# One row for every node: edge-free nodes in fused tiles between the stages of a graph network

## The chip, the cores and the metric

The kernel runs on one core of one Trainium2 chip. The metric is the device time of one execution in microseconds, the median of several runs. A matmul runs on TensorE; VectorE, ScalarE and GpSimd work beside it, each through its own instructions in order, and they hand work to each other by semaphores. DMA queues move data between device memory and the core; "indirect" transfers, which GpSimd issues, pick or place rows by a list of indices.

## The reference

There are N = 10000 nodes with rows of D = 512 numbers, and E = 2500 edges, sorted by destination. Two networks follow each other, each with a residual and a layer norm:

```python
x = layernorm(x + attention(x))     # attention itself adds x
x = layernorm(x + conv(conv(x)) ...)

# attention: scores of q[src] and k[dst], softmax over the edges of one src,
values = segment_sum(att * v[dst], src); values = (values @ W1 + b1) @ W2 + b2
# graph convolution, twice:
self_term = node_vec[:, None] * (x @ W0)
neigh = segment_sum(edge_weight[:, None] * (x @ W1)[src], dst)
h = relu(self_term + neigh + b)
# the second network returns (h + x) * 0.5 before its residual and norm
```

Most nodes have no edge. For such a node the attention adds only a constant, and both neighbour sums are empty, so that its row goes through a norm, two dense products (W0 of either convolution) and a norm. A node that is a source has attention values. A node that is a destination has neighbour sums.

## The kernel before

Rows are worked on in tiles of T = 125: 80 node tiles, and 20 edge tiles in source order or destination order. All products of 125 x 512 by 512 x 512 are done in parts: `product` issues twelve matmuls (high by high, high by low, low by high, over four chunks of 128), after `transpose_tile` has turned the rows with four transposes, ScalarE has rounded a high part (`hi`) and VectorE has made the low part (`lo`).

The program is a list of eight stages. `end_part()` puts a barrier of all engines between two of them. Within one, each engine has a list of instructions written out by hand: a loop over tiles (`tiles`, `at`), in which every part is called some tiles ahead or behind.

1. *Prelude*: weights are split into high and low parts; `key_row` holds the keys of all edges in every partition (spread over them by matmuls into `spread`); biases; the first norms.
2. *Project*: 20 edge tiles, three products (q, k, v) each; ScalarE ranks each edge among all others (`rank`); rows are scattered to `by_src`.
3. *Scan*: the maxima and sums over equal sources by scans along rows on VectorE; W1·W2 is multiplied out; 20 node tiles go through `first_dense` (names `s_o_`): x plus a constant, norm, first dense product.
4. *Attend*: 20 source tiles: sums, attention product, norm, dense product and first convolution product. Their rows go to `pairs_by_src` and `z_rows`. `slot_dst` is a table from node to destination place.
5. *Conv1*: neighbour sums of 20 destination tiles. TensorE adds the matches within a tile (`own_sums`) and what is carried from the tile before (`carried`, both into `c_sum`), with `keys` for the next. GpSimd gathers `z_rows` into `c_g`. The other 60 node tiles go through `first_dense` (`c_o_`). Each of the 80 `first_dense` tiles writes a pair, the normed row and the first dense sum, to `halves`, 500 KB a tile.
6. *Hidden*: 20 source tiles get their neighbour sum and one product of the second convolution (`h_out`), and are scattered into `halves`.
7. *Conv2*: the neighbour sums of the second convolution, stored and added into `halves` by accumulating transfers.
8. *Tail*: all 80 node tiles: the pair is loaded from `halves`, `nb` filled and gathered from `neigh2`, second dense product, residual, norm, store to `out`.

So a node can have a row as a node and another as a source, and `halves` brings them together.

## Time and profile before

| | |
|---|---|
| median of the runs shown | 1418.6 us (1417.82 to 1421.13) |
| profiled execution | 1414.8 us, its span 1413.0 |
| TensorE matmuls busy | 1200.5 us, 85% |
| VectorE, ScalarE, GpSimd busy | 843.2, 579.4, 644.4 us |
| granted TensorE clock | 0.922 of full |
| moved by DMA | 230.58 MB |

The span runs from the first to the last instruction. An engine's busy time is the sum over its instructions; that of TensorE has no full peak in it, since matmuls overlap in its pipeline. The granted clock is the share of the full 2.4 GHz that the chip let TensorE have, on average. Since the stages have different limits, shares over the whole span say little; each stage is read by itself.

### The profile page before, as it was taken

To read this page: it belongs to the slowest core of one execution; us is meant where nothing else is said; L and a number is where in the kernel's file an instruction comes from. 1 tells how busy PE (TensorE), PEld (TensorE's weight loads), DVE (VectorE), ACT (ScalarE), POOL (GpSimd) and SP (SyncE) were. 2 spreads that over 40 slices of the span, in tenths; PEclk is the share of its full clock that TensorE was granted. 3 is DMA by queue.
4 is the path that set the end of the run, shared out by engine and by line. 5 is a ranking of instruction groups with operands and counts; after the bars stand their busy time and mean duration, and the time that the engine had idled before them with its cause. 6 is when DMAs were issued, how large, how long until landed. Compare 5 with 4: busy or idle time off the path is not lost. (4 is left out here: it accounts for less than half of the span.)

```text
span 1413.0 us, 18951 instructions
## 1 busy us (share of the span) xinstructions
PE 1200.5 (85%) x5170; PEld 887.2 (63%) x5170; DVE 843.2 (60%) x1963; ACT 579.4 (41%) x1040; POOL 644.4 (46%) x523
## 2 busy tenths in 40 slices
PE   8899996679779999949999995766664699999997
PEld 3588885358668888827777773544321577777775
DVE  5677663675567776526666662212231388888887
ACT  2566662343333434214444442222111255555554
POOL 6577752452264585026554441443485233333332
PEclk9999998778979999969999997787887799999999
DMA  7133321324625664267777776677599687777774
GB/s 213 37 85 86 82 67 33 120 91 129 196 65 121 115 153 116 84 176 221 238 242 242 244 231 183 180 199 215 140 185 170 179 230 225 220 221 217 218 215 141
DMA packets 149413, 230.58 MB, mean 163 GB/s; under 512 B 72339, under 2 KB 72514, under 8 KB 149349
## 3 DMA queue, kind: packets, MB, share of 16 engines
q1 hardware_dynamic: 79505, 178.86, 42.7%
q0 software_dynamic: 68768, 50.94, 16.6%
q8 instruction: 28, 0.46, 0.1%
q14 instruction: 36, 0.29, 0.1%
q10 hardware_dynamic: 1076, 0.02, 0.0%
HBM read 137.90 MB, written 112.89 MB: 177 GB/s over the span
## 5 line engine op out<-in xcount | busy, mean ns | idle before, releaser
L1947 POOL DMA_INDIRECT t_nb<-neigh,slots x80 | 102.4, 1280 | 214.4 <-ACT t_nb L1977 200.6
L191 PE MATMUL t_mm<-w_dense_hi,t_hi 128*125 128x512 f32 x320 | 135.4, 423 | 15.9 <-DVE t_lo L1991 15.1
L191 PE MATMUL t_mm<-w_dense_hi,t_lo 128*125 128x512 f32 x320 | 127.2, 397 | 0.0
L191 PE MATMUL t_mm<-w_dense_lo,t_hi 128*125 128x512 f32 x320 | 127.0, 397 | 0.0
L1971 ACT ACTIVATE t_res<-t_s,t_rs 125x512 f32<-125x512 f32 x80 | 65.3, 816 | 136.3 <-DVE t_rs L2029 136.3
L191 PE MATMUL c_o_mm<-w_dense_hi,c_o_hi 128*125 128x512 f32 x240 | 99.5, 415 | 0.0
L333 ACT ACTIVATE waste<-key_row,key_col 125x2500 bf16<-125x2500 f32 x40 | 94.7, 2370 | 4.9 <-PEq L161 4.9
L191 PE MATMUL c_o_mm<-w_dense_lo,c_o_hi 128*125 128x512 f32 x240 | 94.7, 395 | 0.0
L191 PE MATMUL c_o_mm<-w_dense_hi,c_o_lo 128*125 128x512 f32 x240 | 94.7, 395 | 0.0
L1991 DVE SCALAR_TENSOR_TENSOR t_lo<-t_tp,t_hi 128x500 fp32r<-128x500 f32 x80 | 54.4, 680 | 64.3 <-ACT t_hi L1957 64.3
L1540 POOL DMA_INDIRECT c_g<-z_rows,dplace x20 | 25.5, 1274 | 141.7 <-PE c_sum L1614 84.0
L749 POOL TENSOR_TENSOR c_o_x<-c_o_x,half_c 125x512 f32<-125x512 f32 x60 | 75.9, 1292 | 29.0 <-DMA c_o_x<-in_x 28.5
L191 PEld LDWEIGHTS t_mm<-w_dense_hi,t_hi 128*125 128x125 f32 x320 | 59.9, 187 | 45.3 <-DVE t_lo L1991 29.4
L182 PE MATMUL t_tp<-ident,t_pair 125*128 125x125 f32 x320 | 48.3, 274 | 27.0 <-DMA t_pair<-halves 27.0
L191 PEld LDWEIGHTS t_mm<-w_dense_hi,t_lo 128*125 128x125 f32 x320 | 59.9, 187 | 15.4
L1998 DVE SCALAR_TENSOR_TENSOR t_h<-t_mm,diag,t_nb 125x512 f32<-125x512 f32 x80 | 60.1, 751 | 13.1 <-DMA t_nb<-neigh,slots 6.5
L191 PEld LDWEIGHTS t_mm<-w_dense_lo,t_hi 128*125 128x125 f32 x320 | 60.1, 188 | 11.6
L278 POOL DMA_INDIRECT xg<-in_x,idx x40 | 54.0, 1350 | 25.5 <-POOL idx L273 15.5
L182 PEld LDWEIGHTS t_tp<-ident,t_pair 125*128 125x128 f32 x320 | 40.2, 143 | 39.4 <-DMA t_pair<-halves 28.3
L1676 POOL DMA_INDIRECT h_nb<-neigh,in_place x20 | 26.1, 1305 | 77.3 <-issue 44.0
L807 DVE TENSOR_TENSOR c_o_lo<-c_o_tp,c_o_hi 128x500 fp32r<-128x500 f32 x60 | 40.1, 669 | 34.9 <-ACT c_o_hi L774 34.9
L766 ACT ACTIVATE c_o_pair<-c_o_x,c_o_rs 125x512 f32<-125x512 f32 x60 | 48.9, 814 | 28.8 <-DVE c_o_rs L802 28.8
(319 smaller groups left out, 3395.8 us busy)
## 6 DMA issues: line engine op xcount, KB each, us to landing
t_pair<-halves SPq DMA_DIRECT2D x80, 448.0 KB
halves<-c_o_pair SPq DMA_DIRECT2D x60, 448.0 KB
out<-t_res SPq DMA_DIRECT2D x80, 224.0 KB
c_o_x<-in_x SPq DMA_DIRECT2D x60, 224.0 KB
halves<-s_o_pair SPq DMA_DIRECT2D x20, 448.0 KB
pairs_by_src<-a_pair SPq DMA_DIRECT2D x20, 448.0 KB
h_pair<-pairs_by_src SPq DMA_DIRECT2D x20, 448.0 KB
s_o_x<-in_x SPq DMA_DIRECT2D x20, 224.0 KB
```

The costliest lines, as they stand in the source:

```text
L182: last = nc.tensor.transpose(bank[:, P * k:P * k + T], rows[:, P * k:P * (k + 1)], ident[0:T, 0:T])
L191: last = nc.tensor.matmul(bank[0:T, :], a[:, k, 0:T], b[:, k, :], start=(n == 0), stop=(n == 3 * KC - 1))
L278: pool.indirect_dma_start(xg[j][b4][:, :], None, x, bass.IndirectOffsetOnAxis(ap=idx[b4][:, j:j + 1], axis=0), bounds_check=bound["N"], oo ...
L333: nc.scalar.activation(waste[:, j, :], key_row[:, j, :], ACT.Sign, scale=-1.0, bias=key_col[:, j, bass.ds(a.t, 1)], accum_out=sums[:, j, b ...
L749: nc.gpsimd.tensor_tensor(xt[b4][:, :], xt[b4][:, :], half_c[:, :], ALU.add).then_inc(o_y, 1)
L766: nc.scalar.activation(pair[bp][:, 0:D], xt[b4][:, :], ACT.Identity, scale=rs[b][:, 1:2], bias=rs[b][:, 2:3])\
L807: nc.vector.tensor_tensor(lo[b][:, :, 0:T], chunks(tp[:, :]), hi[b][:, :, 0:T].bitcast(F32), ALU.subtract)\
L1676: pool.indirect_dma_start(nb[b4][:, :], None, neigh1, bass.IndirectOffsetOnAxis(ap=in_place[:, a.t:a.t + 1], axis=0), bounds_check=bound[" ...
L1947: pool.indirect_dma_start(nb[t % 4][:, :], None, neigh2, bass.IndirectOffsetOnAxis(ap=slots[:, t:t + 1], axis=0), bounds_check=bound["E"], ...
L1971: nc.scalar.activation(res[b4][:, :], s2[b4][:, :], ACT.Identity, scale=rs[b][:, 1:2], bias=rs[b][:, 2:3]).then_inc(t_res, 1)
L1991: nc.vector.scalar_tensor_tensor(lo[b][:, :, 0:T], chunks(tp[b][:, :]), 0.0, hi[b][:, :, 0:T].bitcast(F32), ALU.max, ALU.subtract).then_in ...
L1998: nc.vector.scalar_tensor_tensor(h2[b][:, :], mm[b][0:T, :], diag[:, 1, bass.ds(a.t, 1)], nb[b4][:, :], ALU.mult, ALU.add).then_inc(t_h2, 1)
```

## The change

Every node now has one row in one order: 40 tiles of nodes without an edge (`FT`), then 20 tiles of destination places, then 20 tiles of source places. A node that is a source is worked on at its source place alone. Places that no node needs are filled up with further edge-free nodes (`choose`, taken from `free_list`).

To know which nodes are which, the prelude counts the edges of every node: VectorE compares node numbers with edge numbers (`hot`), and 40 bf16 matmuls add the counts into `hist_ps`; running sums give each node its number, and `node_table` is stored. In project each tile has four more matmuls (`listing`), which turn the numbers into the list `free_list`, from small matrices that VectorE makes (`spots`).

`halves`, `slot_dst`, `fill` and `first_dense` of before are gone. In their place `node_tiles` takes a tile the whole way: gather of x, constant, norm, first dense product, second dense product, norm, scatter to `out`. In a step k every engine does its parts for several tiles; its banks and buffers `mm1`, `mm2`, `hi`, `lo`, `pre`, `h2` exist once each. The first 8 tiles run in scan, and the pipeline is empty again behind them. From conv1 on it runs on over the barriers: the steps 2 to 17 are spread over the rounds of conv1, 18 to 29 over hidden, 30 to 40 over conv2 (`shares`), and the steps from 41 stand in the last stage, which also finishes the source tiles (`e_`). Hidden has two products for each source tile (`convolve`, `dense`) in place of one; conv1 and conv2 store two rows of sums a tile, for the sources and for the destination places (`neigh_d`).

The diff at its core:

```diff
-    halves = dram("halves", (2 * N + E, D), F32)
-    pairs_of_nodes = halves[0:2 * N, :].rearrange("(n h) d -> n (h d)", h=2)
...
-                def fill(a):
-                    b4 = a.buf(4)
-                    if not a.early(4):
-                        act.wait_ge(t_h2, a.t - 3)
-                    nc.scalar.activation(nb[b4][:, :], neigh_b[:, D:2 * D], ACT.Copy).then_inc(t_fill, 1)
...
-                    pool.indirect_dma_start(nb[t % 4][:, :], None, neigh2, bass.IndirectOffsetOnAxis(ap=slots[:, t:t + 1], axis=0),
...
+    held = dram("held", (E, 2 * D), F32)
+    held_h2 = dram("held_h2", (E, D), F32)
+    neigh1 = dram("neigh1", (E + 1, D), F32)
+    neigh2 = dram("neigh2", (E + 1, D), F32)
+    neigh_d = [dram(f"neigh_d{i}", (E, D), F32) for i in range(2)]
+    node_table = dram("node_table", (N, 4), F32)
...
+                        dve.wait_ge(p_listed, a.t - 1)
+                    nc.vector.tensor_tensor(spot[b][:, :, :], numbers[:, :].rearrange("p (o n) -> p o n", o=1).to_broadcast([T, 4, T]),
+                                            list_at[:, 0, cols].rearrange("p (c o) -> p c o", o=1).to_broadcast([T, 4, T]), ALU.is_equal)
+                    nc.vector.tensor_tensor(here[:, :, :], numbers[:, 0:NT].rearrange("p (o n) -> p o n", o=1).to_broadcast([T, 4, NT]),
+                                            list_at[:, 1, cols].rearrange("p (c o) -> p c o", o=1).to_broadcast([T, 4, NT]), ALU.is_equal)\
+                        .then_inc(p_here, 1)
...
+                    for f in range(2):
+                        last = nc.vector.tensor_tensor(worth[b][:, :, f, :], here[:, :, :],
+                                                       values[:, f, cols].rearrange("p (c o) -> p c o", o=1).to_broadcast([T, 4, NT]), ALU.mult)
...
+                def listing(a):
+                    b = a.buf()
+                    pe.wait_ge(p_spot, a.t + 1)
+                    for c in range(4):
+                        last = nc.tensor.matmul(list_ps[0:T, 0:2 * NT], spot[b][:, c, :], worth[b][:, c, :, :].rearrange("p f n -> p (f n)"),
+                                                start=a.early(1) and c == 0, stop=a.turn is None and a.c == ET - 1 and c == 3)
...
+                    def hot(j, space, n, i):
+                        nc.vector.tensor_tensor(space, numbers[:, 0:n].rearrange("p (o n) -> p o n", o=1).to_broadcast([T, ET, n]),
+                                                edge_at[:, i, j * ET:(j + 1) * ET].rearrange("p (t o) -> p t o", o=1).to_broadcast([T, ET, n]),
+                                                ALU.is_equal).then_inc(hist_hot, 1)
+                    hot(0, spot_h, T, 0)
+                    hot(0, here_h[0], NT, 1)
+                    hot(1, here_h[1], NT, 1)
+                    dve.wait_ge(hist_mm, 1)
+                    hot(1, spot_h, T, 0)
...
+                    for j in range(2):
+                        pe.wait_ge(hist_hot, 2 * j + 2)
+                        for t in range(ET):
+                            last = nc.tensor.matmul(hist_ps[0:T, j * NT:(j + 1) * NT], spot_h[:, t, :], here_h[j][:, t, :],
+                                                    start=(t == 0), stop=(t == ET - 1))
+                        last.then_inc(hist_mm, 1)
...
+            def on_gpsimd(pool, k):
+                have(scatter, pool, k - 3)
+                have(gather, pool, k + 5)
+                have(add, pool, k + 4)
...
+            def on_scalar(act, k):
+                have(high1, act, k + 1)
+                have(norm, act, k + 2)
+                have(dev1, act, k + 3)
+                have(finish, act, k - 2)
+                have(high2, act, k)
+                have(dev2, act, k - 1)
...
+            def on_vector(dve, k):
+                have(keep_pre, dve, k)
+                have(scale2, dve, k - 2)
+                have(low1, dve, k + 1)
+                have(stats1, dve, k + 3)
+                have(keep_h2, dve, k - 1)
+                have(low2, dve, k)
+                have(scale1, dve, k + 3)
+                have(stats2, dve, k - 1)
...
+            def on_tensor(pe, k):
+                have(turn1, pe, k + 1)
+                have(second_dense, pe, k - 1)
+                have(turn2, pe, k)
+                have(first_dense, pe, k + 1)
...
+            def first_dense(pe, j):
+                pe.wait_ge(f_lo1, j + 1)
+                if j:
+                    pe.wait_ge(f_pre, j)
+                product(mm1, hi1, lo1, dense1_w).then_inc(f_mm1, 1)
...
+            def second_dense(pe, j):
+                pe.wait_ge(f_lo2, j + 1)
+                if j:
+                    pe.wait_ge(f_h2, j)
+                product(mm2, hi2, lo2, dense2_w).then_inc(f_mm2, 1)
...
+                nc.vector.scalar_tensor_tensor(h2[:, :], mm2[0:T, :], diags[:, 1, j:j + 1], added, ALU.mult, ALU.add).then_inc(f_h2, 1)
+                dve.wait_ge(f_h2, j + 1)
+                if j >= 4:
+                    dve.wait_ge(f_out[j % 4], 16 * (j // 4))
...
+        f_gpsimd, f_scalar, f_vector, f_tensor, f_load = node_tiles("f", tail_sb, tail_ps, EARLY, FT + ET)
+        IN_CONV1, IN_HIDDEN, IN_CONV2 = 18, 30, FT + 1
+        END_STEP = FT + ET + LAST_STEP
...
+                    for c in range(-4, ET + 1):
+                        if 0 <= c < ET:
+                            carried(c)
+                        if 0 <= c + 2 < ET:
+                            own_sums(c + 2)
+                        if c + 4 < ET:
+                            keys(c + 4)
+                        for k in steps[c]:
+                            f_tensor(pe, k)
...
+        neighbour_sums("c1", 0, z_rows, neigh1, shares(EARLY + FIRST_STEP, IN_CONV1, -4, ET + 1))
...
+                def dense(t):
+                    if t:
+                        pe.wait_ge(h_h2, t)
+                    product(h2_ps, hi[t % 2], lo[t % 2], dense2_w).then_inc(h_mm, 1)
...
+                for c in range(-4, ET + 1):
+                    if 0 <= c + 1 < ET:
+                        turn(c + 1)
+                    if 0 <= c < ET:
+                        convolve(c)
+                        dense(c)
+                    for k in steps[c]:
+                        f_tensor(pe, k)
...
+        neighbour_sums("c2", 1, z2_rows, neigh2, shares(IN_HIDDEN, IN_CONV2, -4, ET + 1))
...
+            steps = range(IN_CONV2, max(END_STEP, IN_CONV2 + ET + 3))
...
+                    nc.vector.scalar_tensor_tensor(w[:, :], nb[b4][:, :], 1.0 / 3.0, h2[b4][:, :], ALU.mult, ALU.add).then_inc(e_w, 1)
+                    dve.wait_ge(e_w, t + 1)
+                    if t >= 4:
+                        dve.wait_ge(e_out[b4], 16 * (t // 4))
+                    nc.vector.scalar_tensor_tensor(s[b4][:, :], w[:, :], 0.0, x1[b4][:, :], ALU.max, ALU.add).then_inc(e_s, 1)
...
+                for c, k in enumerate(steps):
+                    if 0 <= c - 2 < ET:
+                        scale(c - 2)
+                    f_vector(dve, k)
+                    if 0 <= c - 1 < ET:
+                        add(c - 1)
...
```

The order of instructions shows three places. The first is TensorE at the start of the prelude, before:

```order
L643 MATMUL spread<-node_f,ident 125x500 x10
L652 MATMUL bias_ps<-stage,shift 125x512 x4
L654 MATMUL bias_ps<-bias_rows,ident 125x512
L652 MATMUL bias_ps<-stage,shift 125x512 x4
L654 MATMUL bias_ps<-bias_rows,ident 125x512
```

and with the change (`hist_ps` holds the counts; the two operands are spaces in which the compared numbers stand):

```order
L774 MATMUL hist_ps<-w_rows,late_w 125x80 x40
L784 MATMUL spread<-node_f,ident 125x500 x10
L788 MATMUL hist_ps<-running,tri 125x3
L796 MATMUL bias_ps<-stage,shift 125x512 x4
L798 MATMUL bias_ps<-bias_rows,ident 125x512
```

The 40 count matmuls have come ahead of `spread`, and one more stands between the keys and the biases.

The second is VectorE at the end of the program. Before, one tile of the tail is (the digit in `t_h_0` is a buffer):

```order
L1998 SCALAR_TENSOR_TENSOR t_h_0<-t_mm,diag,t_nb 125x512
L1991 SCALAR_TENSOR_TENSOR t_lo<-t_tp,t_hi 128x4x125
L2006 SCALAR_TENSOR_TENSOR t_s<-t_h_0,t_pair 125x512
L2024 RECIPROCAL t_rs<-t_rs 125x1
L2011 BN_STATS t_st<-t_s 125x6
L2029 TENSOR_SCALAR t_rs<-t_mv,t_rs 125x1
L2017 BN_AGGR t_mv<-t_st 125x2
```

With the change the second half of a fused step (`f_`) and then the finish of a source tile (`e_`) stand there; the first half of the step, six instructions for the first dense product and the norm of another tile, is ahead of these rows:

```order
L1004 SCALAR_TENSOR_TENSOR f_h<-f_mm,diags,f_nb 125x512
L1008 SCALAR_TENSOR_TENSOR f_s<-f_h,f_x 125x512
L1012 SCALAR_TENSOR_TENSOR f_lo<-f_tp,f_hi 128x4x125
L993 RECIPROCAL f_rs<-f_rs 125x1
L995 TENSOR_SCALAR f_rs<-f_mv,f_rs 125x1
L1018 BN_STATS f_st<-f_s 125x6
L1021 BN_AGGR f_mv<-f_st 125x2
L2171 SCALAR_TENSOR_TENSOR e_w<-e_nb,e_h 125x512
L2175 SCALAR_TENSOR_TENSOR e_s<-e_w,e_x 125x512
L2177 BN_STATS e_st<-e_s 125x6
L2180 BN_AGGR e_mv<-e_st 125x2
```

Where seven instructions finished one tile, nineteen now finish a fused tile and a source tile.

The third is GpSimd in conv1. Before, gathers for the neighbour sums (`c_g`) stand between additions of the constant to node tiles:

```order
L1540 DMA c_g<-z_rows,dplace 125x512
L749 TENSOR_TENSOR c_o_x<-c_o_x,half_c 125x512 x3
L1547 CAST w_dense_hi<-later_w 128x512
L1549 TENSOR_TENSOR w_dense_lo<-later_w,w_dense_hi 128x512
L1540 DMA c_g<-z_rows,dplace 125x512
L749 TENSOR_TENSOR c_o_x<-c_o_x,half_c 125x512 x3
```

With the change a round has a gather, a `choose` of 125 node numbers, and in most rounds the scatter, gather and addition of a fused step:

```order
L1799 DMA dst_pick<-free_list,dplace 125x2
L1792 DMA c_g<-z_rows,dplace 125x512
L909 DMA out<-f_s,nodes 10000x512
L899 DMA f_xt<-in_x,nodes 125x512
L904 TENSOR_TENSOR f_xt<-f_xt,half_c 125x512
L1799 DMA dst_pick<-free_list,dplace 125x2
L1792 DMA c_g<-z_rows,dplace 125x512
L1799 DMA dst_pick<-free_list,dplace 125x2
```

The weight's low parts are gone from here, and two to four indirect transfers stand in a round in place of one.

## Rows read from the trace of the kernel before

**Rows 1.** Windows, one per stage: length; busy us (instructions) by engine; clock; DMA share; GB/s
```profile
0.00:45.00 45.00, 36.37 (x63) 13.59 (x63) 27.22 (x61) 10.89 (x19) 24.50 (x26) 0.97 0.59 168
45.00:245.40 200.40, 187.06 (x872) 150.31 (x873) 127.52 (x376) 117.72 (x135) 123.59 (x113) 0.97 0.26 68
245.40:381.00 135.60, 111.36 (x494) 84.73 (x494) 85.94 (x159) 49.08 (x87) 49.12 (x31) 0.84 0.42 129
381.00:614.50 233.50, 213.28 (x980) 170.93 (x980) 149.24 (x302) 80.02 (x160) 112.68 (x98) 0.95 0.48 112
614.50:871.50 257.00, 239.12 (x1060) 175.11 (x1060) 156.93 (x401) 115.83 (x220) 116.16 (x96) 0.95 0.74 228
871.50:1004.50 133.00, 80.22 (x320) 59.78 (x320) 27.07 (x41) 32.09 (x60) 50.32 (x40) 0.81 0.69 193
1004.50:1100.40 95.90, 51.04 (x101) 19.09 (x101) 26.73 (x63) 13.87 (x40) 65.63 (x40) 0.77 0.79 162
1100.40:1413.00 312.60, 282.05 (x1280) 213.68 (x1280) 242.60 (x560) 159.85 (x320) 102.42 (x80) 0.97 0.75 211
```

**Rows 2.** Timeline of TensorE inside conv1: start, us, line, out<-in, count
```profile
701.81 0.59 PE L182 MATMUL c_o_tp<-ident,c_o_pair 125*128 125x125 f32 x4
...
705.02 1.02 PE L1614 MATMUL c_sum<-totals,c_match 125*125 125x512 f32 x2
...
705.89 1.02 PE L1604 MATMUL c_sum<-c_g,c_match 125*125 125x512 f32 x2
...
706.90 0.34 PE L1596 MATMUL c_keys<-ident,c_key_now 125*125 125x125 f32 x1
...
707.08 0.59 PE L182 MATMUL c_o_tp<-ident,c_o_pair 125*128 125x125 f32 x4
```

**Rows 3.** Timeline of TensorE in the tail: two tiles in succession
```profile
1378.95 0.59 PE L182 MATMUL t_tp<-ident,t_pair 125*128 125x125 f32 x4
...
1382.61 0.59 PE L182 MATMUL t_tp<-ident,t_pair 125*128 125x125 f32 x4
```

**Rows 4.** Groups by line and shape, VectorE: count, total us, mean ns, idle before
```profile
L1998 DVE SCALAR_TENSOR_TENSOR t_h<-t_mm,diag,t_nb 125x512 f32<-125x512 f32 x80 | 60.1, 751 | 13.1 <-DMA t_nb<-neigh,slots 6.5 <-issue 3.5
...
L2006 DVE SCALAR_TENSOR_TENSOR t_s<-t_h,t_pair 125x512 f32<-125x512 f32 x80 | 54.5, 681 | 0.1
...
L2011 DVE BATCH_NORM_STATS2 t_st<-t_s 125x6 f32<-125x512 f32 x80 | 55.6, 695 | 0.0
...
L1991 DVE SCALAR_TENSOR_TENSOR t_lo<-t_tp,t_hi 128x500 fp32r<-128x500 f32 x80 | 54.4, 680 | 64.3 <-ACT t_hi L1957 64.3
...
L2029 DVE TENSOR_SCALAR t_rs<-t_mv,t_rs 125x1 f32<-125x1 f32 x80 | 15.8, 197 | 0.0
```

**Rows 5.** Timelines of VectorE: two rows of the prelude, two of scan
```profile
6.35 0.68 DVE L603 SCALAR_TENSOR_TENSOR key_row<-spread,key_row 125x500 f32<-125x500 f32 x1 [2.61 <-PE spread L643]
...
21.86 0.17 DVE L616 SCALAR_TENSOR_TENSOR key_col<-edge_i,number_c 125x20 f32<-125x20 int32 x1
...
268.66 0.16 DVE L797 RECIPROCAL s_o_rs<-s_o_rs 125x1 f32<-125x1 f32 x1 [0.36 <-ACT s_o_rs L759]
...
268.99 2.74 DVE L985 TENSOR_TENSOR same<-run 9x2499 f32<-9x2499 f32 x1
```

**Rows 6.** Timeline of GpSimd in conv2: one indirect transfer, with the gap before it
```profile
1040.11 1.30 POOL L1803 DMA_INDIRECT c_g<-z_rows,dplace  x1 [0.30 <-issue]
```

**Rows 7.** Timeline of TensorE where hidden, conv2 and tail begin their work
```profile
884.58 1.93 PE L182 MATMUL h_tp<-ident,h_pre 125*128 125x125 f32 x8 [18.72 <-DVE h_pre L1731]
...
1014.93 1.06 PE L1882 MATMUL c_sum<-c_total,c_match 125*125 125x512 f32 x2
...
1104.39 1.10 PE L182 MATMUL t_tp<-ident,t_pair 125*128 125x125 f32 x4 [24.58 <-DMA t_pair<-halves]
```

**Rows 8.** Timeline of TensorE in hidden, around two pauses
```profile
933.22 0.79 PE L191 MATMUL h_out<-w_conv_hi,h_hi 128*125 128x512 f32 x1 [3.95 <-DVE h_lo L1736]
...
933.81 0.63 PE L191 MATMUL h_out<-w_conv_lo,h_hi 128*125 128x512 f32 x1
...
939.31 0.49 PE L191 MATMUL h_out<-w_conv_hi,h_hi 128*125 128x512 f32 x1 [1.23 <-DVE h_lo L1736]
```

More of the change, by code:

```diff
@@ L501, in step @@
                         project(a, 2)
+                    at(listing, a.later(-1))
                 if ahead:
@@ L504, in project_tensor @@
                     return
-                tiles(pe, step, ET, UN)
+                tiles(pe, step, ET, UN, after=1)
             with ExitStack() as ph0:
@@ new lines, in _ @@
+                    nc.vector.tensor_scalar(either[:, 1, :], counts[:, 1, :], 1.0, None, ALU.min).then_inc(list_step, 1)
+                    dve.wait_ge(list_step, 12)
+                    nc.vector.tensor_scalar(counts[:, 2, :], either[:, 0, :], 0.0, None, ALU.is_equal).then_inc(list_step, 1)
+                    dve.wait_ge(list_step, 13)
+                    for j in range(3):
+                        nc.vector.tensor_tensor_scan(running[:, j, :], ones[:, :], counts[:, j, :], 0.0, ALU.mult, ALU.add).then_inc(hist_scan, 1)
@@ L1659, in step, with load @@
-                def step(a):
-                    at(load, a.later(4))
-                    at(store, a.later(-1))
-                tiles(sp, step, ET, UN, before=4, after=1)
-                for b in range(2):
-                    sp.wait_ge(h_store[b], MOVED * (ET // 2))
+                def load(t):
+                    b4 = t % 4
+                    if t >= 4:
+                        sp.wait_ge(e_s, t - 3)
+                    for rows in PARTS:
+                        sp.dma_start(x1[b4][rows, :], held[t * T:(t + 1) * T, 0:D][rows, :]).then_inc(e_in[b4], 16)
+                        sp.dma_start(h2[b4][rows, :], held_h2[t * T:(t + 1) * T, :][rows, :]).then_inc(e_in[b4], 16)
```

1574 lines of the change are left out of this document (806 added, 768 removed).

## The prediction

> **What bounds the kernel now.** I read the windows first, one per stage [rows 1]. In four of the eight stages TensorE is busy for 90 to 93 per cent of the length: project 187.06 of 200.40 us, attend 213.28 of 233.50, conv1 239.12 of 257.00, tail 282.05 of 312.60. There the time is the sum of TensorE's instructions, and what counts is how many are left. Scan (111.36 of 135.60), hidden (80.22 of 133.00) and conv2 (51.04 of 95.90) are different: TensorE stands still for 122 us in the three together, since edge tiles follow each other there through gathers, sums and stores, and no other work is at hand. So the reader is to see two things: 300 products on a full TensorE, and three stages with room.
>
> The DMA engines are busy for three quarters of conv1 and the tail at 228 and 211 GB/s, which is near a limit and not shown to be one.
>
> Then the timelines for the price of a unit. In conv1 one node tile (four transposes, twelve matmuls) takes from 701.81 to 705.02, 3.21 us; the neighbour sums of one destination tile take from 705.02 to 707.08, 2.06 us [rows 2]. In the tail a tile comes every 1382.61 − 1378.95 = 3.66 us [rows 3]: 0.45 more, a wait.
>
> **What the change does to each stage.** Products go from 300 to 280: the 80 tiles with two products each become 40 fused and 20 destination tiles with two each (120), 20 source tiles whose first is in attend as before, and whose second moves into hidden. The copies to and from `halves` disappear. Work moves from conv1 and the tail into hidden and conv2.
>
> *A fused step* costs TensorE 2 × 3.21 = 6.42 us; I take 6.5. VectorE in a step has two multiply-adds with the product, an addition, two low parts, two statistics: 2 × 0.751 + 0.681 + 2 × 0.680 + 2 × 0.695 = 4.93, and six small instructions of at most 0.197 [rows 4], together 6.1 at most. It just fits, and so the step is TensorE's as long as the single banks make no wait. If both products wait as the tail's does, the step is 6.42 + 0.9 = 7.3. That is the upper bound, and 6.3 the lower.
>
> *Prelude*, 45.0 before. New in front of the key rows: four comparisons, 2500, 1600, 1600 and 2500 wide. At 2.74 us for 2499 columns [rows 5] they cost 2.74 + 1.75 + 1.75 + 2.74 = 9.0. Some ten small dependent instructions before them, 0.17 each with a handover (I take 0.25), are 2.5; the last 20 of the 40 histogram matmuls, narrower than a transpose of 0.09 (0.35 for four [rows 2]), 1.8. TensorE does all of them ahead of the `spread` matmuls, so the first key part, now at 6.35 [rows 5], comes some 13 to 15 us later; I take 15. After the keys stand another 22 small instructions, a matmul and their handovers, 7 us. Together +22, between 17 (comparisons twice as fast in bf16, nothing of which a row shows) and 28. **67.**
>
> *Project*, 200.4. Per tile TensorE gets the listing, four fp32 matmuls of 160 columns. Conv1's two 512-wide instructions that make one such matmul start 0.87 apart from the next matmul [rows 2], so 160 columns are 0.27, four 1.1, and 20 tiles 22; with the end copy 23. Bounds: 0.09 per instruction as for a transpose (14 us in all), or 0.43 each as if the width did not count (69 us). The value is nearest to the first, since the width does scale between the rows. VectorE's four extra instructions (1460 columns wide in all, 1.6 to 2.1 us per tile) lie in its 73 us of idle [rows 1]. **223.4.**
>
> *Scan*, 135.6. 20 tiles with one product become 8 tiles with two: four products fewer, −13. But the last three steps now drain through two products, a norm and a scatter, +20, and GpSimd gets 20 `choose` transfers, 1.6 us each (1.30 and a gap of 0.30 [rows 6]), 32 us in a stage in which it was busy for 49; I put +2 on it. **145**, between 136 and 175 (transfers that are wholly on the path).
>
> *Attend* has the same products; `slot_dst` leaves GpSimd, which was not its bound. **233.5.**
>
> *Conv1*, 257. 20 rounds of neighbour sums, with 16 steps among them. The pipeline is empty, so that the steps up to 6 only load, and 7 and 8 do half; nine are whole. A round without a step is GpSimd's: a gather and a choose, 3.2. With one it is 2.06 + 6.5 = 8.6. Start 12 (10.4 in conv2, from 1004.5 to 1014.93 [rows 7], plus the new index arithmetic), end 6: 12 + 10 × 3.2 + 5.2 + 5.6 + 9 × 8.6 + 6 = **138**.
>
> *Hidden*, 133. Twice 2.8 and the transposes, 5.95 a tile, 119; 12 steps of 6.5, 78; start 13 (871.5 to 884.58 [rows 7]) and end 3: **213**.
>
> *Conv2*, 95.9. 10 rounds with a step, 10 without at 2.5 (its 2.06 and a wait), start 10.4, end 6; the eleventh step lies inside the start: 10.4 + 86 + 25 + 6 = **128**.
>
> *End*, in place of the tail's 312.6. It opens without the 24.58 us gap before the tail's first transposes [rows 7], since the fused steps run on. 18 rounds then hold a step and the finish of a source tile; the latter adds to VectorE two additions, statistics and three small ones, 2 × 0.681 + 0.695 + 0.55 = 2.6. So VectorE has 6.1 + 2.6 = 8.7 a round. Three waits on ScalarE's square root, 0.36 each [rows 5], make 9.7; bounds 8.7, and 10.5 with the tail's ratio of 3.66 us to 3.03 busy (242.60 / 80 [rows 1]). A round moves eight blocks of 125 x 512 fp32, 2.05 MB, which at the tail's 211 GB/s takes 9.7 as well, so I go no lower. 18 × 9.7 = 175, 13 for the first rounds, 12 for the drain and the last scatter. **200.**
>
> Sum: 67 + 223.4 + 145 + 233.5 + 138 + 213 + 128 + 200 = 1347.9, against the span of 1413.0: **−65.1**. By terms +22, +23, +9.4, 0, −119, +80, +32, −112.6. The profiled execution took 1414.8, 1.8 more than its span, and the median of the runs shown is 1418.6; I take the difference off that: 1353.5, **1354 us**.
>
> **The rivals.**
>
> *Single banks stall the step.* `pre`, `h2`, both `lo` and both product banks exist once. VectorE stands in order: the addition waits for the second product, and the low part and the statistics of another tile queue behind it. In conv1 and conv2 TensorE's `keys` also waits for a comparison that queues behind VectorE's step. With 7.3 for 6.5 on some 32 steps, +26, and 10.7 for 9.7 on 18 rounds, +18: **1398**. The tail's 64.3 us of waiting before the low part [rows 4] speak for it; against it, that each product here has the other's 3.2 us as cover.
>
> *The clock falls: slower than before.* In hidden the product after a pause of 3.95 us starts at 0.63 us a matmul, the 1.2 GHz level, while one after 1.23 us keeps its rate [rows 8]; scan, hidden and conv2 have granted clocks of 0.84, 0.81 and 0.77, attend and conv1 0.95, the tail 0.97 [rows 1]. The moved work now lies in hidden and conv2. TensorE's share of the new conv1, hidden and conv2 is about 108 + 196 + 108 = 412 us at the full clock. At 0.81 on average it takes 412 × 0.235 = 97 us longer: **1451**. It decides from 65 / 412, an average of 0.86. Against it: the moved work fills the very pauses that cost the clock, and the pauses left, in starts and step-less rounds, are short. The Trainium skill, "TensorE: Matmul & The Clock Gate", Part 1, says that the throttled state is the default and that activity releases it; the rows of hidden agree, and by that rule filled stages would rise to the level of conv1.
>
> *The listing is dear.* At 0.43 us an instruction project grows by 69 in place of 23: **1400**. VectorE's extra work may add to it if the ranks on ScalarE (117.72 of 200.40 busy) shift. Against it, the transposes at 0.09.
>
> **Chances.** My forecast, with a range of its own from 1325 to 1385: 0.60. Banks 0.15, clock 0.13, listing 0.07; a mixture of them near the old time 0.05 (0.03 of it within 0.2 per cent, some 2.8 us, which is about what this measurement tells from no change, 0.01 to either side). Faster 0.83, same 0.03, slower 0.14. The range from 1322 to 1415 leaves out the clock and the lower end of scan's and the prelude's bounds.
>
> **What would show it.** Prelude's end at 67 and project's at 290; listing matmuls some 0.14 us apart; a step in conv1 and hidden with TensorE idle for less than 0.3 us; 8.6 us between `c_sum` of rounds with a step; in the end stage VectorE busy for 90 per cent, 9.7 us a round, TensorE at two thirds; a granted clock above 0.9 in hidden and conv2. I am wrong if a step takes over 7.5 us, if hidden's clock stays near 0.81, or if scan's drain and the front together grow by over 100 us, against the 54 that I put there.

## The result: 1380.9 us for 1418.2, and the profile after

The changed kernel takes 1380.86 us, the median of runs from 1377.63 to 1381.83, and the kernel before took 1418.21 beside it. The ratio is 0.973 with a 95% interval of 0.971 to 0.975. The forecast was 1354 with a range from 1322 to 1415: right in sign and range, 27 us too low. The profiled execution has a span of 1379.8 us; TensorE is busy for 1139.0 us, VectorE for 912.4, GpSimd for 685.6, and 165.43 MB are moved.

The windows by stage of the kernel after, in the columns of [rows 1]:

```profile
0.00:62.40 62.40, 40.58 (x104) 18.02 (x104) 42.05 (x89) 10.79 (x19) 20.14 (x26) 0.97 0.42 123
62.40:302.70 240.30, 213.71 (x1032) 173.88 (x1032) 182.73 (x440) 118.05 (x135) 137.88 (x116) 0.97 0.22 57
302.70:452.10 149.40, 90.96 (x414) 68.36 (x414) 81.38 (x155) 43.43 (x78) 87.52 (x59) 0.80 0.20 51
452.10:686.70 234.60, 214.35 (x980) 171.89 (x980) 149.25 (x302) 80.03 (x160) 82.07 (x66) 0.94 0.42 111
686.70:829.70 143.00, 116.77 (x426) 73.65 (x426) 94.05 (x212) 48.03 (x107) 98.81 (x76) 0.89 0.56 156
829.70:1041.80 212.10, 201.73 (x944) 161.55 (x944) 112.02 (x219) 61.68 (x112) 71.31 (x56) 0.98 0.42 127
1041.80:1180.80 139.00, 117.14 (x452) 76.80 (x453) 92.99 (x205) 47.74 (x106) 67.23 (x53) 0.95 0.55 158
1180.80:1379.80 199.00, 143.81 (x604) 108.44 (x604) 157.94 (x362) 77.57 (x151) 120.66 (x91) 0.87 0.71 198
```

| stage | before | forecast | after | after less forecast |
|---|---|---|---|---|
| prelude | 45.0 | 67 | 62.4 | −4.6 |
| project | 200.4 | 223.4 | 240.3 | +16.9 |
| scan | 135.6 | 145 | 149.4 | +4.4 |
| attend | 233.5 | 233.5 | 234.6 | +1.1 |
| conv1 | 257.0 | 138 | 143.0 | +5.0 |
| hidden | 133.0 | 213 | 212.1 | −0.9 |
| conv2 | 95.9 | 128 | 139.0 | +11.0 |
| tail, end | 312.6 | 200 | 199.0 | −1.0 |
| sum | 1413.0 | 1347.9 | 1379.8 | +31.9 |

The reader is to see that the large terms came as forecast: hidden is full now (TensorE 201.73 of 212.1, clock 0.98 for 0.81), the last stage has lost 114 us. Of the 31.9 us that are missing, 28 lie in project and conv2. In project TensorE is less full than it was: 213.71 of 240.30 (89 per cent) for 187.06 of 200.40 (93).

### The profile page after: what moved, and what is told of

Same layout as the page of the kernel before. It is cut to its first block and busy times, and to the rows that moved or that the text cites. A ratio compares the mean times of both kernels' runs of the same rounds, so it can differ in the third digit from the quotient of the medians.

```text
span 1379.8 us, 16868 instructions
## 1 busy us (share of the span) xinstructions
PE 1139.0 (83%) x4956; PEld 852.6 (62%) x4956; DVE 912.4 (66%) x1983; ACT 487.3 (35%) x868; POOL 685.6 (50%) x543
## 2 busy tenths in 40 slices
DMA packets 123680, 165.43 MB, mean 120 GB/s; under 512 B 64064, under 2 KB 64489, under 8 KB 123605
## 5 line engine op out<-in xcount | busy, mean ns | idle before, releaser
L192 PE MATMUL f_mm<-w_dense_hi,f_hi 128*125 128x512 f32 x416 | 181.2, 436 | 14.2 <-DVE f_lo L978 12.5
L192 PE MATMUL f_mm<-w_dense_lo,f_hi 128*125 128x512 f32 x416 | 171.9, 413 | 0.0
L192 PE MATMUL f_mm<-w_dense_hi,f_lo 128*125 128x512 f32 x416 | 170.7, 410 | 0.0
L909 POOL DMA_INDIRECT out<-f_s,nodes x52 | 64.4, 1239 | 145.4 <-ACT f_s L954 134.3
L192 PEld LDWEIGHTS f_mm<-w_dense_hi,f_hi 128*125 128x125 f32 x416 | 82.3, 198 | 35.5 <-DVE f_lo L978 17.2
L192 PEld LDWEIGHTS f_mm<-w_dense_hi,f_lo 128*125 128x125 f32 x416 | 82.0, 197 | 21.0
L192 PEld LDWEIGHTS f_mm<-w_dense_lo,f_hi 128*125 128x125 f32 x416 | 82.6, 198 | 16.2
L899 POOL DMA_INDIRECT f_xt<-in_x,nodes x52 | 69.5, 1336 | 15.8 <-issue 15.8
L1909 PE MATMUL c_sum<-c_g,c_match 125*125 125x512 f32 x80 | 48.2, 687 | 35.1 <-issue 14.9
L904 POOL TENSOR_TENSOR f_xt<-f_xt,half_c 125x512 f32<-125x512 f32 x52 | 67.0, 1289 | 9.1 <-DMA f_xt<-in_x,nodes 7.7
L1465 POOL DMA_INDIRECT xrow<-in_x,place_i x20 | 25.9, 1295 | 89.3 <-issue 60.2
L183 PE MATMUL f_tp<-ident,f_pre 125*128 125x125 f32 x208 | 32.8, 282 | 27.1 <-DVE f_pre L974 27.1
```

Source lines behind the costliest of these rows:

```text
L183: last = nc.tensor.transpose(bank[:, P * k:P * k + T], rows[:, P * k:P * (k + 1)], ident[0:T, 0:T])
L192: last = nc.tensor.matmul(bank[0:T, :], a[:, k, 0:T], b[:, k, :], start=(n == 0), stop=(n == 3 * KC - 1))
L899: pool.indirect_dma_start(xt[j % 4][:, :], None, x, bass.IndirectOffsetOnAxis(ap=nodes[:, j:j + 1], axis=0), bounds_check=pool_bounds["N"] ...
L904: nc.gpsimd.tensor_tensor(xt[j % 4][:, :], xt[j % 4][:, :], half_c[:, :], ALU.add).then_inc(f_y, 1)
L909: pool.indirect_dma_start(out, bass.IndirectOffsetOnAxis(ap=nodes[:, j:j + 1], axis=0), s2[j % 4][:, :], None, bounds_check=pool_bounds["N ...
L1909: nc.tensor.matmul(sum_ps[t % 3][0:T, :], match[t % 4][:, 0, :], g[t % 4][:, :], start=True, stop=False)
```

## The experiments

The medians below stand beside 1380.9 for the changed kernel; the kernel before had 1419.5 to 1420.0 beside them and 1418.2 beside the 1380.9, so that 2 us between two medians tell nothing. Lengths of stages come from one profiled execution each; attend, the same code in all of them, differs by up to 3 us between these (231.7 to 234.7), so that differences of a stage of that size tell nothing either.

**Project: what holds a tile.** The timeline of project after the change, one tile from one q product to the next, with the rows of all engines that hand on:

```profile
156.57 1.27 DVE L442 TENSOR_TENSOR p_lo<-p_tp,p_hi 128x500 fp32r<-128x500 f32 x2 [0.69 <-ACT p_hi L345]
...
157.97 0.49 PE L192 MATMUL p_q<-w_q_hi,p_hi 128*125 128x512 f32 x1 [0.85 <-DVE p_lo L442]
...
158.34 0.67 DVE L412 TENSOR_TENSOR spot<-numbers,list_at 125x500 f32<-125x500 f32 x1
...
158.59 1.57 POOL L312 TENSOR_TENSOR qk<-qs,ks 125x512 f32<-125x512 f32 x1 [2.54 <-DVE ks L464]
...
158.93 1.58 DVE L414 TENSOR_TENSOR here<-numbers,list_at 125x320 f32<-125x320 f32 x1
...
160.64 0.90 DVE L419 TENSOR_TENSOR worth<-here,values 125x320 f32<-125x320 f32 x2
...
164.03 0.24 DVE L399 BATCH_NORM_AGGREGATE mv<-st 125x2 f32<-125x6 f32 x2
...
164.38 0.29 ACT L352 ACTIVATE rs<-mv,eps 125x2 f32<-125x2 f32 x1 [5.49 <-DVE mv L399]
...
164.58 2.38 ACT L360 ACTIVATE waste<-key_row,key_col 125x2500 bf16<-125x2500 f32 x1
...
166.96 0.57 ACT L344 ACTIVATE p_hi<-p_tp 128x500 fp32r<-128x500 f32 x1
...
168.03 1.27 DVE L442 TENSOR_TENSOR p_lo<-p_tp,p_hi 128x500 fp32r<-128x500 f32 x2 [0.69 <-ACT p_hi L345]
...
169.36 0.49 PE L192 MATMUL p_q<-w_q_hi,p_hi 128*125 128x512 f32 x1 [0.78 <-DVE p_lo L442]
```

A tile takes 169.36 − 157.97 = 11.39 us, and the q product waits 0.78 to 0.85 for the low parts. The low parts wait for ScalarE's high parts, which stand behind the rank of the source (2.38), which stands behind the deviation, which waits for VectorE's moments, which stand behind the statistics, which stand behind the listing's matrices (`spot`, `here`, `worth`), which stand behind the low parts of the tile before: a loop of 168.03 − 156.57 = 11.46 us. And `here` with 320 columns takes 1.58 us, `spot` with 500 takes 0.67. The first experiment moves one line:

```diff
                     at(reciprocal, a.later(3))
+                    at(spots, a)
                     at(place, a.later(1))
                     at(low, a.later(1))
                     at(k_rows, a)
-                    at(spots, a)
```

> Only the place of one part in VectorE's list of project is changed: the four small matrices of the listing (spots) are made ahead of the rank's rounding, where VectorE waits for ScalarE, in place of after the k rows. Theory A (project is bound by a loop over VectorE and ScalarE in which spots stands with 3.1 us a tile: low part, k rows, spots, v rows, statistics, deviation on ScalarE, rank, high part, low part): a tile falls from 11.4 to about 10.0 us, project from 240 to about 212, the whole by 20 to 30 us. Theory B (TensorE's four listing matmuls, 1.25 us a tile, are what project pays): the matmuls are the same, so nothing, within 3 us.

Measured: 1362.1 us, ratio to before 0.959 (0.955 to 0.962), so 18.8 less. The timeline of this kernel:

```profile
152.49 0.50 PE L192 MATMUL p_q<-w_q_hi,p_hi 128*125 128x512 f32 x1
...
157.24 0.47 DVE L414 TENSOR_TENSOR here<-numbers,list_at 125x320 f32<-125x320 f32 x1
...
157.84 0.89 DVE L419 TENSOR_TENSOR worth<-here,values 125x320 f32<-125x320 f32 x2
...
160.65 1.28 POOL L312 TENSOR_TENSOR qk<-qs,ks 125x512 f32<-125x512 f32 x1 [1.82 <-DVE ks L464]
...
162.84 0.50 PE L192 MATMUL p_q<-w_q_hi,p_hi 128*125 128x512 f32 x1
```

A tile takes 162.84 − 152.49 = 10.35 us, and over 100 to 220 us TensorE is busy for 120.00 of 120.00 us, where the changed kernel has 112.64. Theory B is out, since the matmuls are the same, and the loop of theory A is gone. The gain was a little under the range given, since TensorE becomes the bound at 10.35 us a tile, above the 10.0 expected. Project is 286.9 − 63.0 = 223.9 us long. But the line that was moved changes two things at once. `here` now takes 0.47 and GpSimd's product `qk` 1.28: in the kernel after both ran in the same 1.6 us, and each took 1.57 or more. `worth` starts 0.60 us behind `here` now (157.24 to 157.84), and 1.71 in the kernel after (158.93 to 160.64), so that the meeting with GpSimd makes up 1.1 us of that loop. Without it the loop would take about 11.46 − 1.11 = 10.35 us, which is just what TensorE needs: by this estimate the meeting is most of the 18.8 us, and the place in the loop alone would have cost little. No run separates the two.

A run with only one of the four listing matmuls left, meant to ask after their price, gave no result. The next one asks whether a listing matmul costs its own time once TensorE is the bound, with four more of them on zeros:

```diff
                     for c in range(4):
+                        for _ in range((0, 1, 1, 2)[c]):
+                            nc.tensor.matmul(list_ps[0:T, 0:2 * NT], spot[b][:, c, :], blank[:, :], start=False, stop=False)
                         last = nc.tensor.matmul(list_ps[0:T, 0:2 * NT], spot[b][:, c, :], ...
```

> On top of the kernel with spots made earlier, four more matmuls a tile of the listing's shape with an operand of zeros, added to the same sums. Theory A (with spots out of the loop TensorE bounds project, and the listing costs what its matmuls take): a tile from 10.4 to 11.6 us, 25 us more than the kernel with spots earlier alone, about 1387. Rival (VectorE still bounds project): at most 5 us more.

Measured: 1380.9 us, 18.8 more than with `spots` earlier alone, by the medians. In the middle of project a tile takes 11.43 us for 10.35: four matmuls cost 1.08 us, and 20 tiles would make 21.6. The expected 25 came from the 1.25 us from the start of the first to the end of the last instruction; they overlap with the product that follows. The rival (5 us at most) is out.

**Conv1 and conv2: the own sums.** TensorE in conv2 after the change, first at its start, then in two rounds:

```profile
1048.65 2.04 PE L1909 MATMUL c_sum<-c_g,c_match 125*125 125x512 f32 x2 [5.07 <-DMA c_g<-z_rows,dplace]
...
1050.69 1.04 PE L183 MATMUL f_tp<-ident,f_x 125*128 125x125 f32 x4
...
1059.00 1.02 PE L1918 MATMUL c_sum<-c_none,c_match 125*125 125x512 f32 x2
...
1070.83 1.02 PE L1918 MATMUL c_sum<-c_total,c_match 125*125 125x512 f32 x2
...
1081.61 1.09 PE L1909 MATMUL c_sum<-c_g,c_match 125*125 125x512 f32 x2 [1.24 <-DVE c_own L1851]
...
1082.64 1.02 PE L1918 MATMUL c_sum<-c_total,c_match 125*125 125x512 f32 x2
...
1088.56 1.09 PE L1909 MATMUL c_sum<-c_g,c_match 125*125 125x512 f32 x2 [2.83 <-issue]
```

The first rounds lost more than the forecast gave them: TensorE waits for the gather until 1048.65, and only then comes a whole fused step (from 1050.69 to 1057.95, 7.3 us), so that the first `carried` stands at 1059.00, 17.2 us after the stage's start, where 10.4 was put. Later two rounds with one step take 1082.64 − 1070.83 = 11.81 us, of which 1.24 go at 1081.61 into a wait for `c_own`, which VectorE makes behind the whole fused step. Five of the 20 rounds have this wait, 6.4 us in all. Two more rounds, behind two step-less ones in a row, take 12.9 and 13.2 us: there the own sums begin 2.83 us (1088.56) and 3.15 us late. The profile names no releaser for these two; by the program what is left to wait for is the gather `c_g`, which GpSimd has issued some 4 us before. The experiment is about the first wait and puts `c_own` inside the step:

```diff
                 have(stats1, dve, k + 3)
+                if between:
+                    between()
                 have(keep_h2, dve, k - 1)
...
-                        for k in steps[c]:
-                            f_vector(dve, k)
-                        if 0 <= c < ET:
-                            keep_own(c)
+                        own_of = (lambda c=c: keep_own(c)) if 0 <= c < ET else None
+                        for k in steps[c]:
+                            f_vector(dve, k, own_of)
+                            own_of = None
+                        if own_of:
+                            own_of()
```

> In conv1 and conv2 the part that keeps a tile's own sums on VectorE stands inside the fused step, before the part that waits for the second product, and no longer behind the whole step. Theory C (TensorE's next sums wait 1.25 us for that part in each round that follows a round with a step): a pair of rounds in conv2 falls from 11.8 to about 10.6 us, conv1 and conv2 lose 8 us each, the whole 12 to 18. Rival (the waits move to another part of VectorE's list, or the gathers bound the round): within 3 us.

Measured: 1374.5 us, ratio to before 0.968 (0.965 to 0.972), so 6.4 less, between the two expectations. TensorE in conv2 of this kernel:

```profile
1062.33 1.02 PE L1922 MATMUL c_sum<-c_total,c_match 125*125 125x512 f32 x2
...
1073.35 0.34 PE L1905 MATMUL c_keys<-ident,c_key_now 125*125 125x125 f32 x1 [0.65 <-ACT c_key_now L1819]
...
1073.53 1.02 PE L1922 MATMUL c_sum<-c_total,c_match 125*125 125x512 f32 x2
```

The pair takes 11.20 us: the wait for `c_own` is gone, and half of it has come back as 0.65 us at the keys, for `c_key_now`, which ScalarE writes behind its own part of the step. Theory C names the right place; the price was too high, since another wait stood right behind, and since only five rounds of conv2 had the wait at all. The 6.4 us that `c_own` cost there are gone, TensorE now waits 4.9 for `c_key_now`, and the two long rounds are still there (14.4 and 13.3 us). By the profiles conv1 has lost 7.2 us (135.8 for 143.0) and conv2 2.8 (136.2 for 139.0).

**Where the gain comes from.** All steps into the last stage:

```diff
-        IN_CONV1, IN_HIDDEN, IN_CONV2 = 18, 30, FT + 1
+        IN_CONV1, IN_HIDDEN, IN_CONV2 = 2, 2, 2
```

> All fused steps behind the first 8 tiles are put into the last stage (2 to 62), none into conv1, hidden and conv2. Same products, same transfers. Theory D (the gain comes to a good part from filling the pauses of conv1, hidden and conv2): these three fall from 143, 212 and 139 us to about 85, 150 and 70, as their pauses come back, the last stage grows from 199 to about 434, and the whole is 30 to 60 us slower. Rival (the gain is that of the 20 products and 65 MB that are gone, wherever the steps stand): within 10 us.

Measured: 1429.3 us, ratio to before 1.007 (1.004 to 1.010), 48 more than the changed kernel: with the same products and transfers it is a little slower than the kernel before. Its windows for conv1, hidden, conv2 and the last stage:

```profile
683.60:773.30 89.70, 56.54 (x102) 21.43 (x102) 32.67 (x77) 16.01 (x44) 52.23 (x40) 0.77 0.65 184
773.30:911.20 137.90, 123.66 (x560) 98.67 (x560) 41.07 (x63) 23.86 (x41) 25.53 (x20) 0.94 0.50 149
911.20:997.20 86.00, 55.71 (x100) 21.35 (x100) 28.07 (x61) 13.87 (x40) 25.52 (x20) 0.74 0.61 179
997.20:1428.50 431.30, 356.16 (x1664) 280.85 (x1664) 340.91 (x796) 183.50 (x352) 254.41 (x196) 0.92 0.49 134
```

TensorE's first step in that last stage:

```profile
1021.47 1.09 PE L183 MATMUL f_tp<-ident,f_x 125*128 125x125 f32 x4 [28.54 <-ACT f_x L928]
```

The first three lose 53.3, 74.2 and 53.0 us, together 180.5, and the last one grows by 232.3. So the steps cost 52 us less among the edge tiles, which is more than the whole gain of 37: theory D holds, the rival (within 10 us) is out. Not all of the 52 are pauses filled. The first step comes 24 us behind the start of the last stage here, since the pipeline has to be filled while TensorE has nothing else to do; in the kernel after it comes with the stage's start (1180.82). The rest, some 28 us, is the price of a step: 6.44 us where only steps run, and 180.5 / 33 = 5.5 among the edge tiles (the products of the 39 steps are those of 33, since the first ones only load). The granted clock goes the same way in conv1 and conv2: without the steps it is 0.77 and 0.74, with them 0.89 and 0.95. Hidden, which now has two products a tile, keeps 0.94 without them. How much of the 28 us is the clock was not separated.

**Prelude.** VectorE in the prelude after the change: the first comparison, the first and last key part, the last small instruction.

```profile
7.13 2.76 DVE L713 TENSOR_TENSOR late_w<-numbers,edge_at 125x2500 bf16<-125x2500 f32 x1
...
21.31 0.68 DVE L683 SCALAR_TENSOR_TENSOR key_row<-spread,key_row 125x500 f32<-125x500 f32 x1 [4.48 <-PE spread L784]
...
36.24 0.68 DVE L683 SCALAR_TENSOR_TENSOR key_row<-spread,key_row 125x500 f32<-125x500 f32 x1 [0.99 <-PE spread L784]
...
41.82 0.23 DVE L698 TENSOR_TENSOR list_at<-listed_f,listed_b 125x80 f32<-125x80 f32 x1
```

The first key part has moved from 6.35 [rows 5] to 21.31, 15.0 as forecast, and the chain behind the keys takes 5.1 us. In the experiment the comparisons stand between the key parts, two key parts and one comparison in turn, and TensorE counts behind the spread matmuls that are ready:

```diff
...
+                    hots = ((0, spot_h, T, 0), (0, here_h[0], NT, 1), (1, here_h[1], NT, 1), (1, spot_h, T, 0))
+                    for n in range(2 * BQ):
+                        keys(1 - n // BQ, n % BQ)
+                        if n % 2 and n // 2 < len(hots):
+                            if n // 2 == 3:
+                                dve.wait_ge(hist_mm, 1)
+                            hot(*hots[n // 2])
...
```

> Only the prelude's order is changed: VectorE makes two key parts between two of the four comparisons, and TensorE counts after the spread matmuls that are ready, in place of all comparisons and counts first. Theory E (the front pays for the comparisons because the key parts, which leave VectorE idle 1.0 us in 1.67, queue behind them): the prelude falls from 62.4 to about 48 us, the whole by 10 to 16. Rival (the path of the front is the weights and norms, or the chain of small instructions behind the keys): less than 5 us.

Measured: 1367.6 us, ratio to before 0.963 (0.959 to 0.967), 13.3 less. VectorE in this prelude:

```profile
7.91 0.68 DVE L683 SCALAR_TENSOR_TENSOR key_row<-spread,key_row 125x500 f32<-125x500 f32 x1 [0.77 <-PE spread L784]
...
10.07 2.75 DVE L713 TENSOR_TENSOR late_w<-numbers,edge_at 125x2500 bf16<-125x2500 f32 x1
...
33.70 0.23 DVE L698 TENSOR_TENSOR list_at<-listed_f,listed_b 125x80 f32<-125x80 f32 x1
```

The last small instruction comes at 33.70 in place of 41.82, 8 us earlier, and project begins at 55.1 in place of 62.4. That is 7 us and not 14, so half of the measured gain is shown in the prelude by this profile; the rest is spread over later stages (attend 231.7 for 234.6) and may be the difference between two executions. Theory E has the right place, and its size stays open.

**The three together.**

> The place of spots, the place of the own sums and the order of the prelude together. If the three are separate terms, as theories A, C and E have it, they add: 19 + 6 + 14 = 39 us less than the changed kernel, about 1342. Rival (they share a wait): under 30 us.

Measured: 1348.6 us, ratio to before 0.949 (0.946 to 0.953), 32.2 less than the changed kernel; the three gains by themselves add up to 38.4. The prelude is 54.9 us, project 223.8, conv1 and conv2 138.2 and 137.3. They are separate terms but for some 6 us, which medians that range over 3 us and more do not settle.

**The last stage.** A round there takes 9.48 us in the kernel after and with the three changes, with VectorE busy for 115.39 of 135.00 us (85 per cent, from 1205 to 1340). The rest is two waits for ScalarE in each round, 0.36 us for a square root (at 1236.15, for example) and, in the kernel after:

```profile
1237.91 0.68 DVE L978 TENSOR_TENSOR f_lo<-f_tp,f_hi 128x500 fp32r<-128x500 f32 x1 [0.38 <-ACT f_hi L921]
```

Two ways to shorten the round, on top of the three. First, ScalarE scales the neighbour sums (`third`), and GpSimd adds:

```diff
+                    nc.scalar.activation(nb[b4][:, :], nb[b4][:, :], ACT.Copy, scale=1.0 / 3.0).then_inc(e_third, 1)
...
+                    nc.gpsimd.tensor_tensor(w[t % 2][:, :], nb[b4][:, :], h2[b4][:, :], ALU.add).then_inc(e_w, 1)
...
-                    nc.vector.scalar_tensor_tensor(w[:, :], nb[b4][:, :], 1.0 / 3.0, h2[b4][:, :], ALU.mult, ALU.add).then_inc(e_w, 1)
```

> On top of the three together, in the last stage ScalarE takes a third of the neighbour sums and GpSimd adds the second dense sum, so that VectorE has one instruction of 0.69 us less in each of 20 rounds. Theory F (VectorE bounds the last stage, 8.7 of 8.9 us a round): a round falls to about 8.2, the whole by 10 to 14 us against the three together. Rival (GpSimd's addition and VectorE's lock each other out, or the transfers bound the round): within 4 us, or slower.

Measured: 1349.0 us, no gain. A round takes 9.3 us, with VectorE at 80 per cent. The row of VectorE that shows where the time went:

```profile
1234.31 0.68 DVE L981 TENSOR_TENSOR f_lo<-f_tp,f_hi 128x500 fp32r<-128x500 f32 x1 [0.90 <-ACT f_hi L924]
```

It waits 0.90 us for ScalarE's high part, 0.38 before, since the new instruction stands ahead of that part in ScalarE's list. Theory F in its simple form is out: the round is VectorE's work and its waits. Second, without the join, ScalarE finishes the source tile behind the fused step:

```diff
-                    if 0 <= c - 2 < ET:
-                        finish(c - 2)
                     f_scalar(act, k)
+                    if 0 <= c - 2 < ET:
+                        finish(c - 2)
```

> On top of the three together, in the last stage ScalarE finishes a source tile behind the fused step and no longer ahead of it. Theory G (VectorE's round there is its 8.7 us of work plus its waits for ScalarE, 0.38 us for the high part that queues behind the finish and 0.36 for the square root): a round of 9.4 falls by 0.3 to 0.4, the whole by 6 to 8 us against the three together. Rival (the round is bound by transfers, at 217 GB/s): within 3 us.

Measured: 1342.7 us (ratio to before 0.946, 0.944 to 0.948); 5.9 less than the three together; a round takes 9.00 us, 0.48 less, and the last stage 190.2. The low part has no wait any more. Theory G holds, with a little more in the round and a little less in the whole than it expected, and the transfers were not the bound: in 135 us of that stage (1160 to 1295) they now run at 233 GB/s, where it was 217. Both together, with the scaling a round ahead:

> As the join on GpSimd, but ScalarE takes the third of the neighbour sums a round earlier and behind the fused step, and finishes the source tile behind it too, so that the high part waits for neither. Theory G (there the freed 0.69 us went into a longer wait for the high part, 0.90 for 0.38): a round falls to 8.4 to 8.7 us, the whole by 12 to 18 against the three together. Rival (transfers bound the round): within 4 us.

Measured: 1340.8 us (ratio to before 0.944, 0.942 to 0.946), 8 less than the three and 2 less than the finish alone, which runs that overlap do not tell apart. A round takes 8.92 us and not the expected 8.4 to 8.7. VectorE and GpSimd in one round:

```profile
1231.35 1.29 POOL L2148 TENSOR_TENSOR e_w<-e_nb,e_h 125x512 f32<-125x512 f32 x1
...
1231.65 1.54 DVE L1011 SCALAR_TENSOR_TENSOR f_s<-f_h,f_x 125x512 f32<-125x512 f32 x1
```

The low part no longer waits. But the residual addition `f_s`, 0.69 us in this stage with the finish alone, takes 1.54 here in most rounds: it lies under GpSimd's `e_w`, and the 0.69 us that were taken off VectorE are paid there.

## Why the prediction was right, and where it was not

*Windows and units: right.* TensorE was the bound of the full stages, and the fused step costs 6.43 us where nothing stalls it. TensorE in conv1 after the change, from a step's first transposes to the next neighbour sums:

```profile
742.92 0.59 PE L183 MATMUL f_tp<-ident,f_x 125*128 125x125 f32 x4
...
746.14 0.59 PE L183 MATMUL f_tp<-ident,f_pre 125*128 125x125 f32 x4
...
749.35 1.02 PE L1918 MATMUL c_sum<-c_total,c_match 125*125 125x512 f32 x2
```

Each half takes 3.2 us. So the forecast of hidden (212.1 for 213) holds by its mechanism: two tiles and a step take 18.51 us there, for 2 × 5.95 + 6.5 = 18.4. That of the last stage (199.0 for 200) holds with VectorE as the bound, 8.74 us of a round for the 8.7 forecast. The waits were named less well: in place of three of 0.36 for the square root there is one, and one of 0.38 for the high part, which the forecast did not have. So a round is 9.48 for 9.7, and that the two come so near is in part luck. The other ground for 9.7, the transfers at 211 GB/s, is out: the round fell to 9.00 with the same bytes.

*Project: the step that failed.* The forecast said that the listing adds 1.1 us a tile on TensorE and that "VectorE's four extra instructions (1460 columns wide in all, 1.6 to 2.1 us per tile) lie in its 73 us of idle". The first part is right: 1.06 a tile (10.35 for 9.29) once nothing else holds it. The second is wrong in two ways: the four instructions took longer, and VectorE's idle time was not free. The loop through ScalarE was there before, once in each tile of 9.3 us, and only part of it was a wait that could give way. VectorE's timeline in the kernel before shows that part, at the addition that takes TensorE's v product:

```profile
160.90 0.69 DVE L429 TENSOR_TENSOR row<-p_v,v_bias 125x512 f32<-125x512 f32 x1 [1.03 <-PE p_v L191]
```

The four instructions and the gap behind them take 3.1 us (158.34 to 161.45), since `here` met GpSimd's product; the wait of 1.03 us is gone after the change, and 9.3 − 1.0 + 3.1 = 11.4 is the tile that was measured. Moving them gave 18.8 us; the miss in project is 16.9. With the forecast's 2.0 or so in place of 3.1 the loop would be some 10.3 us, no longer than TensorE's 10.35. So of the two errors it is the size that decided, by this estimate, and the size was off since the forecast did not ask what GpSimd runs at that moment. The forecast's rival of a dear listing is out: it would have made project 269 us, and its matmuls cost 0.27 each and not 0.43. Its aside that VectorE's extra work may matter through the ranks on ScalarE came nearest to what happened.

*Conv2 and conv1: mis-sized.* That "the eleventh step lies inside the start" is wrong, as shown: it comes behind the wait and costs 7.3 us, so that the start is 17.2 − 10.4 = 6.8 us longer. The rounds, from one `carried` to the next, say where the rest is. Of those with a step most take 8.5 us for 8.6, but two take 12.9 and 13.2, which is 8.8 us more in the two: there the own sums wait 2.83 and 3.15 us, probably for their gather. The ten rounds without a step take 27.0 us for 25: five of them 3.3, with 1.2 to 1.3 for `c_own`, and five 2.0 to 2.1. Shorter rounds near the end and the end itself give some 6 us back. Conv1's start is the 12.0 that was forecast; its 5.0 us above the forecast lie in the rounds, one of which takes 12.7 with such a wait of 3.33 us at the own sums. No experiment touched these three long rounds.

*Prelude: right place, mis-sized.* The comparisons took 2.76 and 1.78 us (9.1 for 9.0), the first key moved by 15.0, and the chain behind took 5.1 for 7. Where the other 2.7 of the 4.6 us came from, by which the forecast was too high, was not traced.

*Scan: 13.8 us more for 9.4.* GpSimd's transfers and one addition grew by some 16 us under VectorE's scans (below). Whether this or the drain sets its length was not tried.

*The rivals.* Single banks hardly stall the step where TensorE is the bound: over 52 tiles the products waited 12.5 us for a low part in all. The transposes of `f_pre` waited 27.1 us for VectorE, 19.7 of them between 1205 and 1340 in the last stage, where VectorE is the bound anyway. What of that rival came true is the queue behind VectorE's list in conv1 and conv2, 6.4 us by the experiment. The clock did not fall in the stages that were filled. The three have 0.89, 0.98 and 0.95, where 0.81 was the rival's price; with the steps taken out again conv1 and conv2 fall to 0.77 and 0.74, so there the work that fills the pauses is what holds it up. In the last stage, where TensorE waits for VectorE, it is 0.87, and 0.97 in the tail before.

## What to carry to other kernels

Work that runs among other stages' pauses can be cheaper than by itself: the same 33 steps cost 180 us among the edge tiles and 232 behind them, and about half of the difference is a pipeline that need not be filled a second time. An engine's idle time is no cover as long as it is not known what it waits for: follow the wait round to the same engine in the next tile, and if that loop is as long as the tile, put new instructions where the engine waits, not where it has work queued. And look at what the other engines run in the same moment. One line moved gave 18.8 us here; by the estimate above most of it came from the second point, and no run tells the two apart.

## What the runs showed of the hardware

VectorE and GpSimd can hold each other up for whole instructions. In scan after the change, VectorE's scan over 2500 columns and a subtraction of as many, and three of GpSimd's indirect transfers, the first and the last of them under these:

```profile
344.37 5.34 DVE L1280 TENSOR_TENSOR_SCAN top<-gap,run 8x2500 f32<-8x2500 f32 x1
...
344.42 6.38 POOL L1154 DMA_INDIRECT src_pick<-free_list,place_i  x1 [0.30 <-issue]
...
351.10 1.27 POOL L1154 DMA_INDIRECT src_pick<-free_list,place_i  x1 [0.30 <-issue]
...
359.63 2.74 DVE L1285 TENSOR_TENSOR top<-val,top 8x2500 f32<-8x2500 f32 x1
...
360.20 3.33 POOL L1154 DMA_INDIRECT src_pick<-free_list,place_i  x1 [0.30 <-issue]
```

A `choose` takes 1.27 us by itself and 6.38 when it begins with the scan; it ends 1.1 us behind the scan's end. Under the subtraction it takes 3.33. An addition on GpSimd that met the scan before it took 5.10 us for 1.29. It works the other way as well: `here` 1.58 for 0.47 in project, `f_s` 1.54 for 0.69 in the last stage, both under an addition or product of GpSimd. The Trainium skill, "SBUF — State Buffer", Who interferes with whom, says that these two engines share one pair of ports as an exclusive lock, that a VectorE instruction with two inputs in the core's memory contends with GpSimd's reads, and that issue order decides who waits; in these rows it is the later one that is held up. The same section reports a probe in which such an addition or subtraction did not stall transfers that GpSimd issues, and infers that the making of their descriptors does not need what it takes; the 3.33 us differ from that, and the measurement decides. Whether the transfer was held up in that, or in reading its list of places, these rows do not tell. The forecast had weighed none of it, although the trace of the kernel before has it for GpSimd's arithmetic: a low part `w_lo` that starts at 276.52, under a scan of VectorE that runs from 276.15 for 5.62 us, takes 6.32 us there. Its indirect transfers lie under no scan, and most of them take 1.2 to 1.4 us.
